# Attention heads of a fused transformer layer: exponential from PSUM, causal mask as a matmul, V blocks and Wo tiles rescheduled

## The edit

The mask is bfloat16 and is added to the logits in PSUM by a matmul with an identity matrix. VectorE takes only the minimum of a piece, from PSUM; ScalarE takes the exponential from PSUM into one of four bfloat16 buffers, and a second piece has its own minimum, with a correction of the first piece's factor when the probabilities are normalized. A piece of PSUM is released by the exponential (`ex_done`), not by the copy. There is no copy of the logits in SBUF any more; its room holds a third V buffer. The 32 later V blocks are spread over heads 0 to 11 (VFILL), fills and PTB products are cut in halves and placed between the pieces. The load of the third V weight block moves into the Q stage. Twelve Wo tiles have buffers of their own and are loaded in the last heads; ScalarE evicts the products with Wo with the bias alone; the rows of x are added in the down stage. The last head takes its four long slots first.

```diff
-HEAD4 = (("S", 0), ("S", 1), ("S", 2), ("F", 0), ("S", 3), ("S", 4), ("F", 1), ("B", 0),
-         ("S", 5), ("F", 2), ("S", 6), ("S", 7), ("A", 0), ("F", 3))
-HEAD8 = (("S", 0), ("S", 1), ("F", 0), ("S", 2), ("S", 3), ("F", 1), ("F", 2), ("S", 4), ("F", 3),
-         ("B", 0), ("S", 5), ("F", 4), ("S", 6), ("F", 5), ("S", 7), ("F", 6), ("A", 0), ("F", 7))
+VFILL = (3, 3, 3, 3, 2, 2, 2, 3, 3, 3, 3, 2, 0, 0, 0, 0)
...
+def order(h):
+
+    return [4, 5, 6, 7, 0, 1, 2, 3] if h == NH - 1 else [0, 1, 2, 3, 4, 5, 6, 7]
+
+
+def piece(h, i, k):
+
+    before = order(h)[:order(h).index(i)]
+    return 12 * h + sum(len(pieces(x)) for x in before) + k
+
+
+def place(h, i):
+
+    return 8 * h + order(h).index(i)
+
+
+def slot(n):
+    return n // 8, order(n // 8)[n % 8]
+
+
+def half_at(h, half):
+
+    return 2 * h + 1 + (half if h < NH - 1 else 1 - half)
...
-        g = {1: 2, 2: 3}.get(h // 4)
-        v = [("V", g, 4 * (h % 4) + t) for t in range(4)] if g else []
-        f = [u for pair in zip(k, v) for u in pair] if k and v and h % 4 else k + v
+        v, later = later[:VFILL[h]], later[VFILL[h]:]
+        f = [u for pair in zip(k, v) for u in pair] + k[len(v):]
+        if h == 6:
+            f = k + v
...
 def head_items(h):
-    n = len(FILLS[h][1])
-    return [x for x in (HEAD8 if n > 4 else HEAD4) if x[0] != "F" or x[1] < n]
+
+
+
+    spread = [("F", u, x) for u in range(len(FILLS[h][1])) for x in range(2)]
+    slots = [("S", i, k) for i in order(h) for k in range(len(pieces(i)))]
+    cost = [pieces(i)[k] + 400 for _, i, k in slots]
+    out, done, put = [], 0, 0
+    for n, item in enumerate(slots):
+        out.append(item)
+        done += cost[n]
+        if n in ((5, 6) if h < NH - 1 else (3, 4)) and h:
+            out.append(("B", n - (5 if h < NH - 1 else 3), 0))
+        while put < len(spread) * done // sum(cost):
+            out.append(spread[put])
+            put += 1
+        if n == 9 and h < NH - 1:
+            out.append(("A", 0, 0))
+    return out
...
-    Ss = [at("Ss%d" % i, T, F32, RW + 8 * KB * i) for i in range(2)]
-    Pb = [at("Pb%d" % i, T, BF16, RW + 16 * KB + 4 * KB * i) for i in range(2)]
+    V.append(at("V2", 16 * 512, BF16, RW))
+    Pb = [at("P%d" % i, 1280 + 256 * i, BF16,
+             [C2 + 8 * KB, C2 + 10 * KB + 512, RW + 16 * KB, RW + 20 * KB][i]) for i in range(4)]
     Wk = [at("Wk%d" % i, D, BF16, RW + 24 * KB + 4 * KB * i) for i in range(2)]
...
-    Wo = [at("Wo%d" % i, D, BF16, HO + 64 * KB + 4 * KB * i) for i in range(3)]
-    xr = [at("xr%d" % i, TQ, F32, HO + 76 * KB + 4 * KB * i) for i in range(2)]
-    ev = [at("ev%d" % i, TQ, F32, HO + 84 * KB + 4 * KB * i) for i in range(2)]
+    Wo = [at("Wo%d" % i, D, BF16, HO + (48 if i < 4 else 64 - 16) * KB + 4 * KB * i)
+          for i in range(12)]
+    ev = [at("ev%d" % i, TQ, F32, HO + 16 * KB + 4 * KB * i) for i in range(4)]
     inv = at("inv", TQ, F32, XO)
-    act_ = [at("act%d" % i, TQ, F32, XO + 4 * KB * (1 + i)) for i in range(3)]
-    ost = [at("ost%d" % i, TQ, F32, XO + 4 * KB * (4 + i)) for i in range(3)]
+    act_ = [at("act%d" % i, TQ, F32, XO + 4 * KB * (1 + i)) for i in range(2)]
+    xr = [at("xr%d" % i, TQ, F32, XO + 4 * KB * (3 + i)) for i in range(2)]
+    ost = [at("ost%d" % i, TQ, F32, XO + 4 * KB * (5 + i)) for i in range(3)]
...
-    def pe_logits(e, h, i):
    def pe_logits(e, h, i, k):
+
         kt = KT[h % 2]
         q = Qb[:, h * TQ + i * 128:h * TQ + i * 128 + 128]
-        if i == 0:
+        if place(h, i) == 8 * h and k == 0:
             e.wait_ge(S["pu_ev"], UNIT_AT[("K", h, 3)] + 1)
...
+        m = piece(h, i, k)
+        b0 = 2 * (m % 2)
+        n = pieces(i)[k]
+        last = k == len(pieces(i)) - 1
+        if m >= 2:
+            e.wait_ge(S["ex_done"], m - 1)
+        for lo in range(0, n, 512):
+            wd = min(512, n - lo)
+            ii = e.matmul(bank(b0 + lo // 512, 0, wd), q,
+                          kt[:, 1024 * k + lo:1024 * k + lo + wd], start=True,
+                          stop=not (last and lo + wd == n))
+        if last:
+            lo = n - 256
+            ii = e.matmul(bank(b0 + lo // 512, lo % 512, lo % 512 + 256), ident[:, :], mask[:, :],
+                          start=False, stop=True)
+        ii.then_inc(S["s_mm"], 1)
...
     def pe_prog(e):
         for n in range(FILLS[0][0]):
-            pe_unit(e, n)
+            pe_unit(e, n, 0, 16)
         for h in range(NH):
-            for kind, i in head_items(h):
+            for kind, i, k in head_items(h):
                 if kind == "S":
-                    pe_logits(e, h, i)
+                    pe_logits(e, h, i, k)
                 elif kind == "F":
-                    pe_unit(e, FILLS[h][0] + i)
+                    pe_unit(e, FILLS[h][0] + i, 8 * k, 8 * k + 8)
                 elif kind == "A":
-                    pe_pv(e, h, 0)
-                elif h:
-                    pe_pv(e, h - 1, 1)
+                    pe_pv(e, h, 0, 0, 8)
+                else:
+                    pe_pv(e, h - 1, 1, 8 * i, 8 * i + 8)
         e.wait_ge(S["o_ev"], 30)
-        e.wait_ge(S["pu_ev"], len(UNITS))
         for dd in (2, 0, 1):
             e.wait_ge(S["wo_ld%d" % dd], 16)
             if dd == 0:
-                e.wait_ge(S["s_ev"], 12 * NH)
+                pe_pv(e, 15, 1, 0, 16)
+                e.wait_ge(S["ex_done"], 12 * NH)
             for half in range(2):
                 pe_oproj(e, dd, half, 0, 15)
-        pe_pv(e, 15, 1)
+        pe_pv(e, 15, 0, 0, 8)
         e.wait_ge(S["o_ev"], 32)
         for dd in range(16):
             if dd >= 3:
-                e.wait_ge(S["wo_ld%d" % (dd % 3)], 16 * (dd // 3 + 1))
+                e.wait_ge(S["wo_ld%d" % (dd % 12)], 16 * (dd // 12 + 1))
                 e.wait_ge(S["om_ev"], 2 * (dd - 3) + 2)
             for half in range(2):
                 pe_oproj(e, dd, half, 15 if dd < 3 else 0, 16).then_inc(S["om_mm"], 1)
+            if dd == 4:
+                pe_gsum(e, 0)
             if dd == 8:
-                pe_gsum(e, 0)
-            if dd == 13:
                 pe_gsum(e, 1)
...
-    def act_exp(e, n):
-        h, i = n // 8, n % 8
-        nk = 256 * (i + 1)
-        e.wait_ge(S["s_ev"], 12 * h + PIECE0[i + 1])
-        e.activation(Ss[n % 2][:, 0:nk], Ss[n % 2][:, 0:nk], AF.Exp, bias=sm[n % 2][:, 4:5],
-                     scale=-1.0, accum_out=sm[n % 2][:, 5:6]).then_inc(S["ex_done"], 1)
+    def act_exp(e, h, i, k):
+        n = place(h, i)
+        p = piece(h, i, k)
+        c, m = pieces(i)[k], sm[n % 4]
+        if k == 0 and n >= 4:
+            e.wait_ge(S["pt_st%d" % (n % 4)], 16 * (n // 4))
+        e.wait_ge(S["mx_done"], p + 1)
+        if k:
+            e.activation(m[:, 5:6], m[:, 0:1], AF.Exp, bias=m[:, 2:3], scale=-1.0)
+        e.activation(Pb[n % 4][:, 1024 * k:1024 * k + c],
+                     PS[:, 1024 * (p % 2):1024 * (p % 2) + c], AF.Exp,
+                     bias=m[:, 2 * k:2 * k + 1], scale=-1.0,
+                     accum_out=m[:, 3 + k:4 + k]).then_inc(S["ex_done"], 1)
...
+    def act_om(e, dd):
+        for half in range(2):
+            hs = slice(half * 512, (half + 1) * 512)
+            e.wait_ge(S["om_mm"], 2 * dd + half + 1)
+            if half == 0 and dd >= 4:
+                e.wait_ge(S["ev_st%d" % (dd % 4)], 16 * (dd // 4))
+            e.activation(ev[dd % 4][:, hs], bank(2 * (dd % 3) + half), AF.Identity,
+                         bias=bias[:, 48 + dd:49 + dd]).then_inc(S["om_ev"], 1)
...
-    def dve_evict(e, n):
...
+    def dve_min(e, h, i, k):
+
+        n = place(h, i)
+        p = piece(h, i, k)
+        m = sm[n % 4]
+        if k == 0 and n >= 4:
+            e.wait_ge(S["p_done"], n - 3)
+        e.wait_ge(S["s_mm"], p + 1)
+        ii = e.tensor_reduce(m[:, k:k + 1], PS[:, 1024 * (p % 2):1024 * (p % 2) + pieces(i)[k]],
+                             AX.X, AL.min)
+        if k:
+            own(e, ii)
+            ii = e.tensor_tensor(m[:, 2:3], m[:, 0:1], m[:, 1:2], AL.min)
+        ii.then_inc(S["mx_done"], 1)

     def dve_norm(e, n):
-        nk = 256 * (n % 8 + 1)
-        m = sm[n % 2]
-        e.wait_ge(S["ex_done"], n + 1)
-        own(e, e.reciprocal(m[:, 3:4], m[:, 5:6]))
-        if n >= 2:
-            e.wait_ge(S["pt_st%d" % (n % 2)], 16 * (n // 2))
-        e.tensor_scalar(Pb[n % 2][:, 0:nk], Ss[n % 2][:, 0:nk], m[:, 3:4], None,
-                        AL.mult).then_inc(S["p_done"], 1)
+        h, i = slot(n)
+        nk, m, pb = 256 * (i + 1), sm[n % 4], Pb[n % 4]
+        e.wait_ge(S["ex_done"], piece(h, i, len(pieces(i)) - 1) + 1)
+        if i < 4:
+            own(e, e.reciprocal(m[:, 7:8], m[:, 3:4]))
+            e.tensor_scalar(pb[:, 0:nk], pb[:, 0:nk], m[:, 7:8], None, AL.mult).then_inc(
+                S["p_done"], 1)
+        else:
+            own(e, e.scalar_tensor_tensor(m[:, 6:7], m[:, 3:4], m[:, 5:6], m[:, 4:5], AL.mult,
+                                          AL.add))
+            own(e, e.reciprocal(m[:, 7:8], m[:, 6:7]))
```

(190 more changed lines are left out.)

27 lines of the change are left out of this document (10 added, 17 removed).

## What the kernel has to compute

```
xn   = layernorm(x)                          # x: 4 x 2048 x 2048, float32
q, k, v = xn@Wq+bq, xn@Wk+bk, xn@Wv+bv       # 16 heads of 128
attn = softmax(q k^T / sqrt(128) + causal mask) v
attn = attn @ Wo + bo
w_gu, w_p = ternary(w_gate_up), ternary(w_proj)   # scale per group of 64
h    = silu(gate) * up                       # gate, up = xn @ w_gu^T
out  = x + attn + rms_norm(h) @ w_p^T
```

## The kernel as it stood

| | before |
|---|---|
| time, median of 3 runs | 2568.1 us |
| the profiled execution: its own time | 2568.97 us |
| the profiled execution: span of the slowest core (core 7) | 2567.4 us |
| spans of the eight cores | 2548.1 to 2567.4 us |
| TensorE matmul (PE) busy | 2364.9 us, 92% |
| VectorE (DVE) busy | 1278.7 us, 50% |
| ScalarE (ACT) busy | 787.2 us, 31% |
| granted TensorE clock of core 7, mean | 0.974 |

### Profiler output for the unedited kernel

The page is one execution under the profiler, slowest core; times in us unless marked ns, Lnnn a source line. Parts: engine busy times, 40 slices in busy tenths (PEclk is TensorE's granted clock), DMA queues, the critical chain, the costliest instruction groups (busy, mean ns, idle before and its releaser), DMA issues.

```text
span 2567.4 us, 30653 instructions; the slowest of 8 cores (2548.1 to 2567.4 us)
## 1 busy us (share of the span) xinstructions
PE 2364.9 (92%) x11584; PEld 1137.6 (44%) x11584; DVE 1278.7 (50%) x1795; ACT 787.2 (31%) x823; POOL 85.3 (3%) x158
## 2 busy tenths in 40 slices
PE   0999867997997689999999999999999999999999
PEld 0444323443443234455555555555555545555554
DVE  1620166664666612555555555555555555555553
ACT  0111233443444310233333333333333322222220
POOL 1000000000000000000000000000000000000000
PEclk9999988998999789999999999999999999999999
DMA  9934344445454599433333333333333345444441
GB/s 196 250 75 80 48 77 77 85 78 93 82 80 79 100 163 230 99 68 66 66 66 66 66 66 66 66 66 66 66 66 66 66 103 105 101 99 99 99 99 41
DMA packets 219407, 233.19 MB, mean 91 GB/s; under 512 B 188928, under 2 KB 189184, under 8 KB 204672
## 3 DMA queue, kind: packets, MB, share of 16 engines
q0 software_dynamic: 22176, 134.23, 30.7%
q1 hardware_dynamic: 197088, 97.02, 16.3%
HBM read 302.25 MB, written 16.78 MB: 124 GB/s over the span
## 4 chain that ended last, share of the span: by engine, by line
PE 83%; DMA 9%; DVE 5%; issue 2%; ACT 0%; DVEq 0%; SPq 0%; POOL 0%; ACTq 0%; POOLq 0%
PE PS L305 34%; PE PS L326 17%; PE PS L184 9%; PE PS L244 6%; PE PS L199 6%; PE PS L191 4%; PE PS L232 2%; DMA xr<-x_t 2%; DMA PTB<-Pb 2%; DVE Ss L488 2%; PE PS L215 2%; DMA XT_own<-XN 1%; DVE Pb L507 1%; PE PS L255 1%; PE PS L250 1%
## 5 line engine op out<-in xcount | busy, mean ns | idle before, releaser
L305 PE MATMUL PS<-XT_own,w 128*128 128x512 bf16 x4096 | 894.7, 379 | 0.0
L305 PEld LDWEIGHTS PS<-XT_own,w 128*128 128x128 bf16 x4096 | 400.8, 98 | 483.1
L377 ACT ACTIVATE a<-w 128x4096 bf16<-128x4096 bf16 x96 | 346.6, 3611 | 401.8 <-DMA w<-wf_p 306.7
L326 PE MATMUL PS<-Hb,w 128*128 128x512 bf16 x2048 | 447.2, 379 | 1.8 <-DVE Hb L540 1.8
L540 DVE TENSOR_TENSOR Hb<-silu,PS 128x512 bf16<-128x512 bf16 x128 | 87.5, 683 | 479.6 <-ACT silu L385 479.6
L326 PEld LDWEIGHTS PS<-Hb,w 128*128 128x128 bf16 x2048 | 200.3, 98 | 237.2 <-issue 2.3
L364 ACT ACTIVATE Ss<-Ss,sm 128x256 f32<-128x256 f32 (+7 forms) x128 | 160.7, 1256 | 288.5 <-DVE Ss L493 288.5
L385 ACT ACTIVATE silu<-PS 128x512 bf16<-128x512 f32 x128 | 76.4, 597 | 547.9 <-PE PS L305 547.9
L528 DVE SCALAR_TENSOR_TENSOR w<-w,sc 128x1024 uint32<-128x1024 uint32 x192 | 226.0, 1219 | 0.0
L530 DVE TENSOR_TENSOR w<-w,a 128x4096 bf16<-128x4096 bf16 x96 | 220.1, 2293 | 10.7 <-DVE w L528 0.9
L523 DVE TENSOR_TENSOR a<-a,sc 128x4096 bf16<-128x4096 bf16 x96 | 219.4, 2286 | 2.9 <-DVE sc L514 2.9
(11 more groups left out here) (65 smaller groups left out, 1368.9 us busy)
## 6 DMA issues: line engine op xcount, KB each, us to landing
w<-wf_p POOLq DMA_DIRECT2D x96, 1024.0 KB, 7.9
Xf<-x_p SPq DMA_DIRECT2D x16, 1024.0 KB, 6.1
Wq<-wq_p POOLq DMA_DIRECT2D x16, 512.0 KB, 6.8
Wk<-wk_p POOLq DMA_DIRECT2D x16, 512.0 KB, 6.9
Wo<-wo_p POOLq DMA_DIRECT2D x16, 512.0 KB, 10.1
xr<-x_t SPq DMA_DIRECT2D x16, 512.0 KB, 12.8
accd<-ev SPq DMA_DIRECT2D x16, 512.0 KB, 7.8
act<-accd SPq DMA_DIRECT2D x16, 512.0 KB, 4.0
```

What stands on the lines that cost most here:

```text
L305: ii = e.matmul(bank(bk + u), w_stat(j, u, c), XT[0][:, k:k + 512], start=(c == 0), stop=(c == 15))
L326: ii = e.matmul(bank(bk + half), w_stat(j, u, c), Hb[:, k * TQ + half * 512:k * TQ + half * 512 + 512], start=(k == 0), stop=(k == 63))
L377: e.activation(a2[j % 2][:, :], w[j % 4][:, :], AF.Abs, scale=2.0).then_inc(S["abs_done"], 1)
```

## Timing with the edit

New time over old: 0.9885, so faster.

The ratio of the kernel after to the kernel before is 0.9885, 95% interval 0.9848 to 0.9922: faster by 1.15%, or about 2539 us where the kernel before took 2568.1 us (2568.1 x 0.9885). The profiled execution after took 2564.39 us, its slowest core 2562.6 us.

What follows compares the result with a forecast made beforehand. TensorE was taken as the limit of the sixteen heads (330 to 905 us), with 438 us of work in 575 us; of the other 137 us, 137 - 15 - 50 = 72 us gained, giving 2498 us, range 2465 to 2538.

Steps and rivals of the forecast that it cites:

- The early Wo tiles: After head 15: loading Wo tiles early may save a few microseconds.
- Heads 0 to 11 bound by TensorE near full clock: Heads 0 to 11: about 31 us of TensorE work each against roughly 25 us for a head's twelve pieces.
- Spreading the V blocks: Heads 0 to 11: with V blocks spread and masks, about 31 us of TensorE work each, so TensorE becomes the bound.
- One pass of VectorE and one of ScalarE a piece: Each piece's chain: one minimum like the 1225 ns pass for 1024 columns, one exponential like the 1149 ns pass.
- 50 us of idle and low clock left of 137, 72 us gained: Heads, 330 to 905 us: 137 us waiting or lost clock, less 15 for masks and 50 left, gives 72 us gained.
- the last heads, with no V blocks to fill them: Heads 12 to 14 stay near balance; head 15, with nothing to fill it, stays bound by the chain.
- A slower result if held PSUM pieces do not overlap: Heads: VectorE and ScalarE queues stall each other, 4 us a piece, 47 us per last head, about 2610 us; slower 0.04.
- The residual add moved to the end: End of the kernel: moving the residual add there costs about one microsecond.
- The masks' 15 us: Heads: masks add 128 matmuls of 256 columns at 0.12 us each on TensorE, 15 us in all.

## Review

### Why the prediction was wrong

The change makes the kernel faster by 1.15% and not by more because it does two things of opposite sign. Without its bursts of early loads it gains about 86 us up to the start of gate and up, and the bursts take about 51 us of that back (by the two ratios to the kernel before, 0.9885 for the kernel after and 0.9671 without the bursts, 55 us of the whole time). With the loads placed so that they come in no burst in the last heads (four Wo tiles one at a time, the rest after the last transposes), and all else kept but the place of two magnitude passes and their sums, gate and up start at 950.1 us; in the kernel after at 1001.1 us, in the kernel before at 1036.3 us. The bursts are the main cause of the missing gain: one transpose of probabilities beside a Wk tile, four Wo tiles and two weight tiles took 30.6 us to land, one beside eight Wo tiles 25.7 us, against about 4 us in the median, and beside both every computing engine stopped or nearly so. Moving the eight Wo tiles alone behind the last transposes brought gate and up 23.5 us forward, to 977.6 us.

The prediction was 2498 us, from a gain of 72 us; the ratio makes it about 2539 us, a gain of 29 us. Point by point:

- **The early Wo tiles were counted as a small gain ("may save a few microseconds").** This is the step that failed. A load was priced by the wait that it removes, and nothing was set down for what it does to the transfers beside it. The wait that early loading removes is real: with all tiles loaded after the transposes TensorE waited 14.6 us for the first one. But the two bursts that removed it cost about 51 us with the low clock that follows: the granted clock was 0.50 from 760 to 780 us, where TensorE was busy for 2.35 us, and still 0.87 on the mean from 860 to 905 us, after the second hole. The trace before had the sign: its last transpose, beside the load of two weight tiles, took 18.48 us in the chain of waits, and an earlier one, at 865.52 us beside three Wo tiles issued at 865.08 us, 11.92 us.
- **Heads 0 to 11 bound by TensorE near full clock.** Right in kind. From 330 to 740 us the clock-weighted TensorE work rose from 332 to 374 us of 410, and from the first logits at 303 us to 330 us from 11 to 27 us. It did not become full: a third bulk load, 2 MB of V weights between 460 and 600 us, again let transposes take up to 19.8 us, and TensorE was busy 126.49 of 140 us there at a clock of 0.96.
- **Spreading the V blocks.** It fills the first heads, but it is worth less than the prediction's weight on it. With the V blocks back in heads 4 to 11 and the bursts left in, gate and up start 16.4 us later, and a single wait of 20.2 us for a Wk tile, queued behind a V weight block, returns with them; the rest of the change had already raised the work from 330 to 460 us from 82 to 107 us.
- **One pass of VectorE and one of ScalarE a piece.** Right: 1224 ns for the minimum over 1024 columns (1225 ns was taken from the old pass) and 1111 ns for the exponential (1149 ns). The old pass's other parts, the copy, the masked add and the second minimum, are gone.
- **50 us of idle and low clock left of 137, 72 us gained.** This term was too small. From the first logits to the first product with Wo, TensorE lost about 151 us to idle and low clock before and about 120 us after (length of the stage less clock-weighted work, summed over windows); without the bursts about 72 us. The bursts are most of the error, but not all of it. The 137 us left out some 15 us that the kernel before loses between 303 and 330 us. With that, the heads without the bursts are 68.5 us shorter (596.7 to 528.2 us); that this is close to 72 is luck, since the idle left out (about 15 us) and the leftover set too low (22 us) largely cancel. (151 less 72 is 79 and not 68.5 us, because the work itself grew by about 11 us, the masks' matmuls above all.) The rest of the 86 us is mostly the stage of the products with Wo, where "a few" was set down: 136.5 us before, 125.6 us after, 120.8 us without the bursts. What leaves TensorE idle without bursts is in part the last heads, with no V blocks to fill them (28.72 of 40 us busy from 780 to 820 us, clock 0.87), as was expected of them.
- **A slower result if held PSUM pieces do not overlap.** The held PSUM pieces did stop TensorE, but for long (24.0 us at once) only while the exponential waited for a transpose. With all early loads moved behind the last transposes, its waits for the exponential from 740 us on came to 13.6 us in nine, none over 2.8 us.
- **The residual add moved to the end.** About as said: from the start of gate and up to the end it was 1531.1 us before (core 7: 2567.4 - 1036.3) and 1533.1 us after (core 0: 2527.7 - 994.6), 2 us more where about 1 us was forecast.

The masks' 15 us were about right: in the timeline after, at full clock, the matmul behind a mask's started 0.11 us later (645.21 and 645.32 us), which makes 14 us for 128. What is not settled: how much of the 51 us is the first burst's Wo tiles and how much its weight tiles, since they were moved together; what the shorter chain and the spread of the V blocks are each worth with the bursts gone; and which part of the change shortened the stage of the products with Wo.

### What to carry to other kernels

A load moved earlier is not free because its buffer is: look at what else is in flight there, and price small transfers that something waits for (here the transposes) at what they take beside a queue of large ones. In a trace, a hole in which all engines stop while the DMA share is near 1 is read from the longest time to landing, not from the bytes. Spread a prefetch, one tile per step of the work that it runs beside, or hold it until the last small transfer has landed.

### What the runs showed of the hardware

- Loads and transposes on two queues went through the DMA engines in numbers of packets of the same order in the first hole (979 and 1030 from 742 to 771 us), with 4.60 and 0.26 MB, and a transpose to PTB, which took 4.0 us to land in the median of the heads, took 30.6 us. The Trainium skill says under "Issuing engines are not separate DMA queues" (DMA: Bandwidth & Descriptors) that transfers issued by different engines share the same 16 DMA engines; the trace agrees, 97.2% and 9.4% of them in that stretch.
- Normalizing bfloat16 to bfloat16 took 481 ns for 1024 columns; from float32 to bfloat16 it had taken 753 ns. A minimum from PSUM that writes one column took as long (1224 ns) as the pass that also wrote 1024 columns (1225 ns).
